# Interleaving two passes over the weights, and moving a scale row ahead of the quantisation loop, in a ternary-weight FFN / attention / FFN kernel

**Trace summary.** One profiled execution on the slowest core, in us unless ns is written; L12 is line 12 of the kernel. 1 busy time (PEld: TensorE's weight loads), 2 busy tenths in 40 slices (PEclk: granted clock), 3 DMA queues, 4 the chain that ended last, 5 costly groups with the idle time before them and its releaser, 6 DMA issues.

```text
span 5598.3 us, 47130 instructions; the slowest of 8 cores (5572.4 to 5598.3 us)
## 1 busy us (share of the span) xinstructions
PE 2698.9 (48%) x13650; PEld 1335.8 (24%) x13650; DVE 1716.3 (31%) x3335; ACT 769.9 (14%) x1240; POOL 500.8 (9%) x414
## 2 busy tenths in 40 slices
PE   0000346566555544645656456465323456655555
PEld 0000134444333311111111111111111344433343
DVE  3221663333333362221212212221016623333333
ACT  2112111111000030201111111111011111000010
POOL 0000211001111100000000000000102100111111
PEclk9999987777777755555555555555665677777777
DMA  8434012222222310000000000000450122222222
GB/s 271 158 104 172 16 68 68 68 68 68 68 68 68 75 48 10 6 4 9 3 8 6 6 8 6 4 6 4 43 123 28 68 68 68 68 68 68 68 66 63
DMA packets 179858, 317.73 MB, mean 57 GB/s; under 512 B 68000, under 2 KB 84384, under 8 KB 170400
## 3 DMA queue, kind: packets, MB, share of 16 engines
q1 hardware_dynamic: 123296, 281.15, 16.2%
q0 software_dynamic: 56320, 33.57, 5.5%
HBM read 260.11 MB, written 58.72 MB: 57 GB/s over the span
## 4 chain that ended last, share of the span: by engine, by line
PE 40%; DMA 25%; DVE 16%; issue 12%; ACT 4%; POOL 1%; SPq 1%; DVEq 1%; POOLq 0%; ACTq 0%
DMA vtm<-qnbf 5%; DMA w2t<-w2q 3%; DMA xwork<-tmpe 3%; DMA out<-tmpe 3%; DMA wstr<-w2t 3%; PE psE L442 3%; PE psE L680 3%; PE psF L442 3%; PE psF L681 3%; PE psB L518 3%; PE psB L442 2%; PE psA L605 2%; DMA wstr<-w1t 2%; DMA xwork<-tmpo 2%; DVE nrow L688 2%
## 5 line engine op out<-in xcount | busy, mean ns | idle before, releaser
L442 PE MATMUL psE<-k1S,w1qbf 128*128 128x258 bf16 (+1 forms) x1408 | 223.6, 309 | 478.0 <-DVE tmpe L521 425.2
L680 PE MATMUL psE<-pblk,vtm 128*128 128x512 bf16 x320 | 184.8, 578 | 381.1 <-DMA vtm<-qnbf 299.0
L459 ACT ACTIVATE uS<-psC,cbS 128x256 f16<-128x256 f32 x256 | 121.1, 473 | 1719.7 <-PE psC L458 1719.7
L442 PEld LDWEIGHTS psE<-k1S,w1qbf 128*128 128x128 bf16 x1408 | 150.5, 109 | 525.3 <-issue 491.6
L518 PE MATMUL psB<-k2S,w2t 128*128 128x256 bf16 x1024 | 197.4, 271 | 116.7 <-DMA w2t<-w2q 41.7
L344 PE MATMUL psS<-onescol_bf,xbF 128*128 128x1 bf16 x256 | 13.2, 165 | 473.1 <-ACT xbF L334 469.5
L521 DVE TENSOR_TENSOR tmpe<-psB,betb 128x256 f32<-128x256 f32 x32 | 13.5, 424 | 668.0 <-PE psC L518 595.5
L442 PE MATMUL psF<-k1S,w1qbf 128*128 128x258 bf16 (+1 forms) x1408 | 218.1, 304 | 0.0
L518 PE MATMUL psD<-k2S,w2t 128*128 128x256 bf16 x1024 | 199.3, 274 | 2.4
L518 PE MATMUL psE<-k2S,w2t 128*128 128x256 bf16 x1024 | 199.1, 274 | 2.4
L518 PE MATMUL psC<-k2S,w2t 128*128 128x256 bf16 x1024 | 198.7, 273 | 2.4
(11 more groups left out here) (255 smaller groups left out, 4818.7 us busy)
## 6 DMA issues: line engine op xcount, KB each, us to landing
w2t<-w2q SPq DMA_DIRECT2D x512, 256.0 KB, 3.1
wstr<-w1t SPq DMA_DIRECT2D x16, 2048.0 KB, 11.8
wstr<-w2t SPq DMA_DIRECT2D x64, 512.0 KB, 4.9
w1qbf<-w1q SPq DMA_DIRECT2D x16, 1024.0 KB, 7.4
w1q<-wqb SPq DMA_DIRECT2D x8, 1024.0 KB, 4.7
w2q<-wqb SPq DMA_DIRECT2D x32, 256.0 KB, 2.2
xs0t<-x SPq DMA_DIRECT2D x8, 1024.0 KB, 15.7
xwork<-xs0t SPq DMA_DIRECT2D x8, 1024.0 KB, 3.9
```

The costliest lines, as they stand in the source:

```text
L442: O("pe", lambda e, fc=fc, dc=dc, hp=hp, lo=lo, hi=hi, n=n: e.matmul(hp[:, 0:n], w1qbf[:, fc * DH + dc * 128: fc * DH + (dc + 1) * 128], k ...
L459: O("act", lambda e, cp=cp, dc=dc: e.activation(out=uS[:, dc * GRP:(dc + 1) * GRP], in_=cp[:, 0:GRP], func=AF.Silu, bias=cbS[:, dc:dc + 1] ...
L680: O("pe", lambda e, jc=jc, pp=pp, njc=njc, pi=pi: e.matmul(psE[:, 0:512], vtm[pi][:, jc * 128:(jc + 1) * 128], pblk[pp][:], start=(jc == 0 ...
```

**Old kernel.**

| | before |
|---|---|
| time, median of 2 runs | 5616.35 us (5596.0 to 5636.71) |
| the profiled execution's own time | 5599.82 us |
| its span (slowest core) | 5598.3 us |
| PE / DVE / ACT / POOL busy | 48% / 31% / 14% / 9% |
| chain that ended last | PE 40%, DMA 25%, DVE 16%, issue 12%, ACT 4%, POOL 1% |
| granted TensorE clock, core means | 0.714 to 0.720 |

**Computes.**

```python
def act_quant(x):
    scale = 127.0 / jnp.clip(jnp.max(jnp.abs(x), axis=-1, keepdims=True), 1e-05)
    return jnp.clip(jnp.round(x * scale), -128, 127) / scale
def weight_quant(w):
    scale = 1.0 / jnp.clip(jnp.mean(jnp.abs(w)), 1e-05)   # mean over the whole matrix
    return jnp.clip(jnp.round(w * scale), -1, 1) / scale
def bit_linear(x, w):                                     # forward value
    return jnp.einsum('bsd,hd->bsh', act_quant(x), weight_quant(w))
def ffn(x, w1, conv_w, conv_b, w2):
    h = bit_linear(x, w1)                                 # 1024 -> 4096
    h = silu(depthwise_conv1d(h, conv_w, conv_b))         # 3 taps along the tokens
    return bit_linear(h, w2)                              # 4096 -> 1024
x = x + 0.5 * ffn(layernorm(x), w1, conv_w, conv_b, w2)
x = x + attention(layernorm(x), wq, wk, wv, wo)           # causal, 8 heads
x = x + 0.5 * ffn(layernorm(x), w1, conv_w, conv_b, w2)
```

**Patch.** In `emit_W` the two passes are put in another order: first pass over w1, then the scale of w1 (`fold(0, ...)`), then for each of the 8 pieces of w1 its second pass followed by the first pass of four pieces of w2, then the scale of w2, then the second pass over w2. In `emit_tail` the lines that make `rowE` and `betb` move from the middle of the quantisation loop (after slice 4 of 16) to a place ahead of the reciprocal from which `s2b2` is made. Nothing is computed that was not computed before, except that one small matmul becomes two.

```diff
--- before.py
+++ after.py
@@ -263,33 +263,39 @@
                 wcs = wsb("wcs", [128, 64], F32)
                 wtT = [wsb("wtT0", [128, DH], F32), wsb("wtT1", [128, DH], F32)]
 
-                pieces = [("w1", c, DH) for c in range(8)] + [("w2", c, DM) for c in range(32)]
-
                 def src_ap(wn, c, wid):
                     d = d_w1t if wn == "w1" else d_w2t
                     return d[c * 128:(c + 1) * 128, 0:wid]
 
-                for ci, (wn, c, wid) in enumerate(pieces):
-                    p = ci % 4
+                ringc = [0]
+                qc = [0]
+
+                def wload(wn, c, wid):
+                    p = ringc[0] % 4
+                    ringc[0] += 1
                     O("sp", lambda e, wn=wn, c=c, wid=wid, p=p: e.dma_start(out=wstr[p][:, 0:wid], in_=src_ap(wn, c, wid)), reads=(f"wstr{p}",), writes=(f"wstr{p}",), sem=f"d{p}", inc=16)
+                    return p
+
+                def pass1_piece(wn, c, wid, ci):
+                    p = wload(wn, c, wid)
                     if ci % 2 == 0:
                         O("act", lambda e, p=p, wid=wid, ci=ci: e.activation(out=wabs[:, 0:wid], in_=wstr[p][:, 0:wid], func=AF.Abs, accum_out=wcs[:, ci:ci + 1]), reads=(f"wstr{p}", "wabs"), writes=(f"wcs{ci}", "wabs"))
                     else:
                         O("dve", lambda e, p=p, wid=wid, ci=ci: e.tensor_reduce(out=wcs[:, ci:ci + 1], in_=wstr[p][:, 0:wid], axis=AX.X, op=ALU.add, apply_absolute_value=True), reads=(f"wstr{p}",), writes=(f"wcs{ci}",))
-                O("pe", lambda e: e.matmul(psS[:, 0:40], ones_f[:], wcs[:, 0:40], start=True, stop=True), reads=tuple(f"wcs{ci}" for ci in range(40)) + ("ones_f", "psSa"), writes=("psSa",))
-                O("dve", lambda e: e.tensor_reduce(out=mwc[:, 0:1], in_=psS[:, 0:8], axis=AX.X, op=ALU.add), reads=("psSa", "mwc"), writes=("mwc",))
-                O("dve", lambda e: e.tensor_reduce(out=mwc[:, 1:2], in_=psS[:, 8:40], axis=AX.X, op=ALU.add), reads=("psSa", "mwc"), writes=("mwc",))
-                for j in range(2):
+
+                def fold(j, lo, hi):
+                    O("pe", lambda e, lo=lo, hi=hi: e.matmul(psS[:, lo:hi], ones_f[:], wcs[:, lo:hi], start=True, stop=True), reads=tuple(f"wcs{ci}" for ci in range(lo, hi)) + ("ones_f", "psSa"), writes=("psSa",))
+                    O("dve", lambda e, j=j, lo=lo, hi=hi: e.tensor_reduce(out=mwc[:, j:j + 1], in_=psS[:, lo:hi], axis=AX.X, op=ALU.add), reads=("psSa", "mwc"), writes=("mwc",))
                     O("dve", lambda e, j=j: e.tensor_scalar(out=mwc[:, j:j + 1], in0=mwc[:, j:j + 1], scalar1=1.0 / (DH * DM), scalar2=1e-5, op0=ALU.mult, op1=ALU.max), reads=("mwc",), writes=("mwc",))
                     O("dve", lambda e, j=j: e.reciprocal(out=mwc[:, 2 + j:3 + j], in_=mwc[:, j:j + 1]), reads=("mwc",), writes=("mwc",))
-                O("dve", lambda e: e.tensor_scalar(out=mwa[:, 0:1], in0=mwc[:, 0:1], scalar1=1.0 / 127.0, scalar2=None, op0=ALU.mult), reads=("mwc",), writes=("mwa",))
-                O("dve", lambda e: e.tensor_scalar(out=mwa[:, 1:2], in0=mwc[:, 1:2], scalar1=0.5 / 127.0, scalar2=None, op0=ALU.mult), reads=("mwc", "mwa"), writes=("mwa",))
-
-                for ci, (wn, c, wid) in enumerate(pieces):
-                    p = ci % 4
-                    q = ci % 2
+                    sc = 1.0 / 127.0 if j == 0 else 0.5 / 127.0
+                    O("dve", lambda e, j=j, sc=sc: e.tensor_scalar(out=mwa[:, j:j + 1], in0=mwc[:, j:j + 1], scalar1=sc, scalar2=None, op0=ALU.mult), reads=("mwc", "mwa"), writes=("mwa",))
+
+                def pass2_piece(wn, c, wid):
+                    p = wload(wn, c, wid)
+                    q = qc[0] % 2
+                    qc[0] += 1
                     j = 2 if wn == "w1" else 3
-                    O("sp", lambda e, wn=wn, c=c, wid=wid, p=p: e.dma_start(out=wstr[p][:, 0:wid], in_=src_ap(wn, c, wid)), reads=(f"wstr{p}",), writes=(f"wstr{p}",), sem=f"d{p}", inc=16)
                     O("act", lambda e, p=p, q=q, wid=wid, j=j: e.activation(out=wtT[q][:, 0:wid], in_=wstr[p][:, 0:wid], func=AF.Copy, scale=mwc[:, j:j + 1]), reads=(f"wstr{p}", "mwc", f"wtT{q}"), writes=(f"wtT{q}",))
                     rne_round(wtT[q][:, 0:wid], (f"wtT{q}",), wtT[q][:, 0:wid], f"wtT{q}")
                     O("dve", lambda e, q=q, wid=wid: e.tensor_scalar(out=wqb[q][:, 0:wid], in0=wtT[q][:, 0:wid], scalar1=-1.0, scalar2=1.0, op0=ALU.max, op1=ALU.min), reads=(f"wtT{q}", f"wqb{q}"), writes=(f"wqb{q}",))
@@ -297,6 +303,17 @@
                         O("sp", lambda e, c=c, q=q: e.dma_start(out=d_w1q[c * 128:(c + 1) * 128, :], in_=wqb[q][:, 0:DH]), reads=(f"wqb{q}",), writes=("w1q_dram",), sem="ds", inc=16)
                     else:
                         O("sp", lambda e, c=c, q=q, wid=wid: e.dma_start(out=d_w2q[c * 128:(c + 1) * 128, :], in_=wqb[q][:, 0:wid]), reads=(f"wqb{q}",), writes=(f"w2q_dram{c}",), sem="ds", inc=16)
+
+                for c in range(8):
+                    pass1_piece("w1", c, DH, c)
+                fold(0, 0, 8)
+                for c in range(8):
+                    pass2_piece("w1", c, DH)
+                    for k in range(4):
+                        pass1_piece("w2", 4 * c + k, DM, 8 + 4 * c + k)
+                fold(1, 8, 40)
+                for c in range(32):
+                    pass2_piece("w2", c, DM)
 
         def emit_sub0(k1S, arow, src_dram, src_buf, copy_to=None, copy_buf="xwork", xs_ext=None, limit=""):
             with contextlib.ExitStack() as s0:
@@ -486,6 +503,11 @@
                     O("dve", lambda e: e.tensor_scalar(out=colsc2[:, 2:4], in0=colsc2[:, 2:4], scalar1=-1.0, scalar2=None, op0=ALU.mult), reads=("colsc2",), writes=("colsc2",))
                     O("dve", lambda e: e.tensor_tensor(out=colsc2[:, 0:2], in0=colsc2[:, 0:2], in1=colsc2[:, 2:4], op=ALU.max), reads=("colsc2",), writes=("colsc2",))
                     O("dve", lambda e: e.tensor_scalar(out=colsc2[:, 0:2], in0=colsc2[:, 0:2], scalar1=1e-5, scalar2=None, op0=ALU.max), reads=("colsc2",), writes=("colsc2",))
+                    for ti in range(2):
+                        O("pe", lambda e, ti=ti: e.matmul(psF[0:1, ti * 128:(ti + 1) * 128], colsc2[:, ti:ti + 1], identf[:], start=True, stop=True), reads=("colsc2", "identf", "psF"), writes=("psF",))
+                    O("dve", lambda e: e.tensor_copy(out=rowE[0:1, 0:256], in_=psF[0:1, 0:256]), reads=("psF", "rowE"), writes=("rowE",))
+                    O("pe", lambda e: e.matmul(psA[:, 0:256], onesrow[:], rowE[0:1, 0:256], start=True, stop=True), reads=("rowE", "onesrow", "psA"), writes=("psA",))
+                    O("dve", lambda e: e.tensor_scalar(out=betb[:], in0=psA[:, 0:256], scalar1=mwa[:, 1:2], scalar2=None, op0=ALU.mult), reads=("psA", "mwa", "betb"), writes=("betb",))
                     O("dve", lambda e: e.reciprocal(out=colsc2[:, 2:4], in_=colsc2[:, 0:2]), reads=("colsc2",), writes=("colsc2",))
                     for ti in range(2):
                         O("pe", lambda e, ti=ti: e.matmul(psF[0:1, ti * 128:(ti + 1) * 128], colsc2[:, 2 + ti:3 + ti], identf[:], start=True, stop=True), reads=("colsc2", "identf", "psF"), writes=("psF",))
@@ -493,17 +515,7 @@
                     O("dve", lambda e: e.tensor_copy(out=rowC[0:1, 256:512], in_=psF[0:1, 0:256]), reads=("psF", "rowCs"), writes=("rowCs",))
                     O("pe", lambda e: e.matmul(psA[:, 0:512], c127row[:], rowC[0:1, 0:512], start=True, stop=True), reads=("rowCs", "c127row", "psA"), writes=("psA",))
                     O("dve", lambda e: e.tensor_copy(out=s2b2[:], in_=psA[:, 0:512]), reads=("psA", "s2b2"), writes=("s2b2",))
-                    for jj in range(4):
-                        p2_ = jj % 2
-                        eng = "pool" if jj % 2 == 0 else "dve"
-                        O(eng, lambda e, jj=jj, p2_=p2_: e.tensor_tensor(out=t32[p2_][:], in0=uS[:, jj * 512:(jj + 1) * 512], in1=s2b2[:], op=ALU.mult), reads=(f"uS{2 * jj}", f"uS{2 * jj + 1}", "s2b2", f"t32_{p2_}"), writes=(f"t32_{p2_}",))
-                        rne_round(t32[p2_][:], (f"t32_{p2_}",), k2S[:, jj * 512:(jj + 1) * 512], f"k2j{jj}")
-                    for ti in range(2):
-                        O("pe", lambda e, ti=ti: e.matmul(psF[0:1, ti * 128:(ti + 1) * 128], colsc2[:, ti:ti + 1], identf[:], start=True, stop=True), reads=("colsc2", "identf", "psF"), writes=("psF",))
-                    O("dve", lambda e: e.tensor_copy(out=rowE[0:1, 0:256], in_=psF[0:1, 0:256]), reads=("psF", "rowE"), writes=("rowE",))
-                    O("pe", lambda e: e.matmul(psA[:, 0:256], onesrow[:], rowE[0:1, 0:256], start=True, stop=True), reads=("rowE", "onesrow", "psA"), writes=("psA",))
-                    O("dve", lambda e: e.tensor_scalar(out=betb[:], in0=psA[:, 0:256], scalar1=mwa[:, 1:2], scalar2=None, op0=ALU.mult), reads=("psA", "mwa", "betb"), writes=("betb",))
-                    for jj in range(4, 16):
+                    for jj in range(16):
                         p2_ = jj % 2
```

**Effect.** About level: a run takes 0.4% more time than it did.

The change makes the kernel slightly slower. Over all fast runs the ratio to the kernel before is 1.004, 95% interval 1.0028 to 1.0051, which on 5605.15 us is 22 us, between 16 and 29. The medians of all runs are 5629.15 us (43 runs, 5618.75 to 5672.22) against 5605.15 us (42 runs, 5590.92 to 5660.51). The profiled execution of after took 5627.33 us.

What follows compares the result with a forecast made beforehand. The prediction took chains, not busy engines, as the bound, in the weight stage the SyncE queue and what it moves. 3 + 27 + 4 = +34 us on 5616 gave 5650 us, 5645 likeliest since part may be hidden, range 5600 to 5680.

Steps and rivals of the forecast that it cites:

- The weight stage: Weight stage: w2's first pass saves about 53 us, but loads queued behind the store cost 56; about +3 us, -15 to +20.
- the strongest case for a faster kernel: Weight stage: w2's loads fill the waits in w1's second pass fully; 53 us less against 31 more, about 5594 us.
- The tail: Tail: betb ahead of the reciprocal adds 3.9 to 4.0 us, GpSimd's 2.26 idle goes; net +1.7, 16 tails +27 us.
- The last group of each FFN: Last group of each FFN: second matmul starts on the first slice, may feel the whole 4 us; some 4 us more.

**Why the prediction was right in sign and size, and which of its steps missed.**

The forecast was 5645 us, some 30 us more than the 5616 of the two runs known then. Measured was 5629, a loss of 22 us (16 to 29) against 5605 over all runs, ratio 1.004; of the 16 us between 5645 and 5629, 11 are in the time of before. The main cause is two waits that got longer with no engine doing more: a chain of small row operations put ahead of the quantisation in 14 token groups, together 21.9 us, and a weight stage in which the loads that were to be hidden are not hidden, 9.7 us. Against them stand 4.5 us that came back in the last groups of the two FFNs. The terms of the forecast were +3, +27 and +4; measured were +9.7, +21.9 and -4.5. The size came out near in part by luck: the weight stage was put 7 us too low, the two others together 14 too high.

**The weight stage: about +3 us was forecast, from 53 saved and 56 paid; it was +9.7.** The reason given held: the w2 loads that should run under the compute are issued behind a store that waits for VectorE, so they do not run during the compute, and the next w1 load queues behind them. The second pass started 58.3 us sooner (53 had been said). The price of a cycle (one w1 piece of the second pass with four w2 loads) was mis-sized: 2 MB at the streaming rate were put at 7 us, but a cycle grew by 8.6 us, from 19.1 to 27.8, seven times, and the way to the first w2 piece by 8.0, together 68 us. Between the store's issue and the next ScalarE pass the DMA engines were busy for 0.88 of the time and moved 276 GB/s (mean of all cores and cycles), where the stream that the 7 us were taken from had 0.95 and 298 GB/s (before, 66 to 116 us). One reason may be that the four loads hold the w1 load back until the first of them has landed and left its buffer, 9 us behind the store's issue (store at 72.46, w1 load at 81.71); this was not tested alone. That the queue's order is the cause was shown with the new weight stage and the old tail, by moving the store behind the four loads, with the same bytes: the cycle fell to 20.4 us, the stage ended at 455.6 us instead of 515.7, and the kernel took 0.993 of the time before (0.9913 to 0.9946). While ScalarE and VectorE worked on a w1 piece, the DMA engines were busy for 0.54 of the time where they had been idle (0.00). That is also what the interleaving can bring once the store is out of its way: the strongest case for a faster kernel had put it at 53 us, and the stage gained 48.5 against before (504.1 to 455.6).

**The tail: +1.7 us each was forecast, and it was +1.56.** A tail, from a group's first `urun` to the copy of the next group's `ab`, went from 33.6 to 35.2 us. The forecast added the whole chain of `betb` in front of the first slice and took off the idle time that GpSimd had in the middle of the loop, and both sides held. With `betb` left out altogether the tail took 31.4 us, so `betb` costs 2.2 us in the middle of the loop (forecast 2.26) and 3.8 us ahead of the reciprocal (forecast 3.9 to 4.0). It costs less in the middle, since a part of its chain ran there beside other work: in before the transposing matmuls ran beside the copy to `s2b2` and GpSimd's first multiply (5510.55 in the timeline below), and the copy to `rowE` at 5517.62 found its input ready, where it waits 1.57 us in after. The forecast took 16 tails; only the 14 with a next group have this price. With this move alone, and the old weight stage, the kernel took 1.0035 of the time before (1.0017 to 1.0053).

**The last group of each FFN: +2 us each was forecast, and it was about -2.** This is the step that failed, and not only in its size. The forecast said that the second matmul starts on the first slice and so feels the whole 4 us of the longer chain. In the kernel before it did not start on the first slice. The timeline of before (core 7) in the last group of FFN 2:

```profile
5510.55 1.32 PE L502 MATMUL psF<-identf,colsc 128*1 128x128 f32 x4
...
5512.89 0.55 DVE L255 TENSOR_SCALAR k2S<-t32a,mcol,nmcol 128x512 bf16<-128x512 f32 x1 [1.47 <-POOL t32a L499]
...
5517.62 0.41 DVE L503 COPY rowE<-psF 1x256 f32<-1x256 f32 x1
...
5518.17 1.19 PE L504 MATMUL psA<-rowE,onesrow 1*128 1x256 f32 x2 [6.30 <-DVE rowE L503]
...
5519.29 0.61 PE L518 MATMUL psB<-k2S,w2t 128*128 128x256 bf16 x2
```

The same place in the timeline of after (core 0):

```profile
5545.47 0.55 DVE L255 TENSOR_SCALAR k2S<-t32a,mcol,nmcol 128x512 bf16<-128x512 f32 x1 [1.47 <-POOL t32a L521]
...
5546.16 0.58 PE L530 MATMUL psB<-k2S,w2t 128*128 128x256 bf16 x2 [2.96 <-DVE k2S L255]
```

In before the first slice begins at 5512.89, but TensorE runs in program order and stands in front of `betb`'s broadcast, which waits for the copy to `rowE` behind four slices. It sat idle for 6.30 us, and the second matmul came 6.4 us behind the first slice. In after it comes 0.7 us behind. So the change removed a wait of TensorE that the forecast had not looked for, 5.7 us in the mean of the cores, and larger than the 3.8 us by which the first slice comes later: the second matmul starts 17.6 us after `urun` instead of 19.5, and the last group is 2.2 us shorter. With `betb` left out of the kernel before it started after 14.0 us, which is the other half of the proof: 3.6 us of the 17.6 are `betb`'s chain. In the 14 other groups TensorE's wait for `rowE` falls as well, from 6.29 to 0.66 us in the mean, and nothing is gained by it: the tails there got longer by the 1.56 us above, since the next group's blocks wait for VectorE anyway.

**What stays open.** Attention is 3.5 us longer, and in the 14 groups with a next one the time from the end of the tail to the end of the second matmul is 5.6 us shorter in sum, in the mean of the traces. The code there is untouched, and with the weight stage changed alone the latter was 6.3 us longer than before, so these are read as differences from run to run; they were not tested further. The end of an unchanged weight stage differs by some 4 us from run to run too (504.1 and 507.6), so the 9.7 us is no sharper than that. Whether the two parts add up exactly can't be said from whole times (17 and 20 us alone, 22 us together, each with an interval of 12 to 20 us in width), and why the extra 2 MB of a cycle cost 8.6 us and not 7 was not tested.

**What to carry to other kernels.**

When loads are to be hidden behind compute, look at what stands ahead of them in the issuing queue, not at where they stand in the code: a store that waits for the end of the compute turns the overlap into a sum, and moving it behind the loads was worth 60 us of a stage here. A small chain of row operations cost its full length where everything waited for it; in the middle of a loop it cost only what it held up (3.8 against 2.2 us here). And for each instruction that is moved, look at all engines in whose order it stands: the one that seems idle may have been held by it.

**What the runs showed of the hardware that had not been expected.**

VectorE's rounding of one slice takes two different times. It is the same instruction on tiles of the same shape, here in the timeline of after (core 0):

```profile
1145.24 1.20 DVE L255 TENSOR_SCALAR k2S<-t32b,mcol,nmcol 128x512 bf16<-128x512 f32 x1
...
1147.60 0.55 DVE L255 TENSOR_SCALAR k2S<-t32b,mcol,nmcol 128x512 bf16<-128x512 f32 x1
```

The first one ran while GpSimd multiplied (1144.74 to 1146.15), took 1.20 us and ended 0.29 us behind it. The second, on the same kind of buffer (`t32b`) but with no GpSimd work left, took 0.55 us. Of the 256 roundings of a core, 112 ran beside a multiply of GpSimd and took 1.19 us in the mean; the other 144 took 0.54. These counts and means are the same in the kernel before, in the change and in all four experiments. No run here took GpSimd's multiplies away, so the cause is not shown. The Trainium skill, "SBUF — State Buffer", section "Who interferes with whom", says that VectorE's `tensor_scalar` can run in a mode that takes the SBUF port pair which it shares with GpSimd, and that whichever comes second then waits for the other's whole instruction; the 1.20 us beside 0.55 agree with that.
